# Decoder layer on one core: key squares as wide products in column groups, a reordered opening, the first context handled ahead of the maxima

## Chip, cores and metric

One Trainium2 chip, one core. The metric is the time of one execution on the device, in microseconds; lower is better.

## What is computed

A decoder layer for 8 elements of 512 tokens with 256 features: causal self attention with 16 heads of 16, cross attention of 4 heads of 64 over a context of 1601 rows of 192 features joined with the 512 tokens, and a top-2 mixture of 8 experts. The edited part belongs to the cross attention. Its keys are normalised per head by the root of their mean square:

```
xn = layernorm(x, ln_x_g, ln_x_b)            # the context
ln = layernorm(latents, ln_l_g, ln_l_b)      # the tokens
q = ln @ Wq.T
kv = concatenate([xn @ Wkv.T, ln @ Wlkv.T], axis=1)
k, v = kv[..., :INNER], kv[..., INNER:]
...
rmsnorm(t, gamma) = t / max(sqrt(sum(t*t)) * 64**-0.5, 1e-8) * gamma
attn = einsum('bhid,bhjd->bhij', rmsnorm(q) * 64**-0.5, rmsnorm(k))
```

The kernel does not scale the keys. It computes the factor of each key and head (`k_inv`) and lets ScalarE multiply the scores by it in the exp (L602).

## The kernel before

Attention and routing run in nine sections. FIRST handles the self attention of element 0. Seven BOTH sections handle the cross attention of one element (steps `l_`, `x_`, `c_v`, `r_`) together with the self attention of the next (`s_`), and load and transform the next context (`load`, `sc_`). LAST handles the cross attention of element 7. The experts follow as a second program.

Every section is one list of steps, made by `steps(kind)`: an opening written out by hand (`OPENING`), a middle in which each step has a position on a scale of cross units (`put(position, name, index)`, sorted), and a tail written out by hand (`TAIL`). All engines walk through the same list in the same order, and each does its share of a step; so a step that waits on an engine holds everything behind it on that engine. Steps with work for TensorE wait for each other by counting semaphores. `PRODUCTS` and `SCORES` say how many PSUM banks a step takes; there are two rings of four banks, `bank()` emptied by VectorE and `sbank()` by ScalarE.

The steps that matter here:

- `c_v`: values of the context from `cT`, two tiles of 128 rows a step, emptied by ScalarE.
- `s_norm`, `s_T`, `s_q`, `s_rest`, `s_parts`, `s_v`: self attention's input is normalised, turned, multiplied into queries and keys (L666, L1044), and these are split into three bf16 parts. ScalarE rounds (L561, L564), VectorE subtracts (L1048 in `s_rest`, L1051 in `s_parts`). On SyncE's queue the six parts go to DRAM (L408), and when all are there, twelve transfers lay them out in `q_stack` and `k_stack` (L413).
- `s_max` (40 steps, L715 and L728 on TensorE, L1012 on VectorE): row maxima of the scores. The first waits for the stacks. `s_maxT` (L762) turns the maxima, and two small transfers put them into `q_stack`; `s_scores` (L720, exps L586) waits for these; `s_sums` (L791) multiplies the exps with the values, four heads in four column groups; `s_head` (L800) turns the sums.
- `l_norm`, `l_T`, `l_q`, `l_k`, `l_v`: the tokens' side of the cross attention. `l_qss`, `l_qn`: squares of the queries summed (L1107, L1108, L1110), their inverse root on GpSimd (L516), and the product (L1114). `l_qT` turns them.
- `l_sq i`: ScalarE squares all 2176 keys of half `i` of the features (L570) into `xk2`, which lies in the space of `pr_x`.
- `l_ss`: TensorE sums the squares per head. There are 17 tiles of 128 keys; each is loaded as weights and multiplied by `halves` (128 x 2, ones in the rows of a head), result in two columns of one bank. In pieces of 5, 5, 5 and 2 tiles for each half (`l_ss 0` to `3` and `4` to `7`). VectorE scales the 128 x 34 sums into `k_ss` (L1123), GpSimd raises them to -1/2 (L522).
- `x_scores` (L860, ahead of it in BOTH a product of one column, L854), `x_sums` (L872): 34 units of the cross attention, exps at L602.
- `sc_stats`, `sc_norm`, `sc_T` (L826, L1098), `sc_k` (L666, L575): the next context normalised, turned into `cT`, and multiplied into the keys `xk`, eight products of up to 512 columns. In all kinds of sections `sc_norm` begins at position 19.5, behind most of `s_max`, and seven of the eight `sc_k` stand in `TAIL`.

## Time and profile before

| | us |
|---|---|
| median of 3 runs | 2188.95 |
| lowest, highest | 2175.69, 2201.05 |
| the profiled execution | 2193.86 |
| its span | 2192.1 |
| TensorE busy | 1911.4 |
| VectorE busy | 1123.5 |
| ScalarE busy | 780.6 |
| GpSimd busy | 391.1 |

The span runs from the first to the last instruction of one profiled execution, and all positions below are microseconds from its start. The profile counts each f32 product twice. Busy shares are averages over sections and stages with different limits, so a stage has to be read by its own rows: what each engine did, how long it was idle before it, and who released it.

### The profile page before, as it was taken

Reading aid. Unit: us, or ns where it says so; the run is one execution under the profiler, and the core shown is the slowest. Engines: PE = TensorE matmul, PEld = TensorE weight load, DVE = VectorE, ACT = ScalarE, POOL = GpSimd, SP = SyncE. Lnnn points to the kernel's source line nnn. Section 1 sums busy time; section 2 is a strip of 40 time slices with the busy share of each in tenths; the row PEclk is TensorE's granted clock in tenths of the full one; section 3 lists DMA queues with packets and bytes.
Section 4 is the critical chain, followed back from the end, with each engine's and each line's share of the span. In section 5 each row is a group of like instructions: output and inputs, shape, how many; then the busy total and the mean of one; then the engine's idle time right before and its main releaser. Section 6 shows DMA issues by size and latency. Waiting matters only on the chain. (4 is left out here: it accounts for less than half of the span.)

```text
span 2192.1 us, 33666 instructions
## 1 busy us (share of the span) xinstructions
PE 1911.4 (87%) x11823; PEld 1088.5 (50%) x11823; DVE 1123.5 (51%) x2376; ACT 780.6 (36%) x1210; POOL 391.1 (18%) x404
## 2 busy tenths in 40 slices
PE   3489989988999899899889998989899948999995
PEld 2146335633563365335534553455346335867764
DVE  7435764586448645855584558456843631202111
ACT  1042444255324533452445343534452713032130
POOL 1003201310141024002300230023004010312303
PEclk9589999999989999999999999999999968999998
DMA  7504200610170017001700260015000003523314
GB/s 247 54 11 92 29 2 33 112 16 2 41 117 3 2 41 119 1 2 52 108 2 1 78 83 2 20 62 68 2 11 8 1 14 112 130 86 65 92 48 105
DMA packets 101569, 113.51 MB, mean 52 GB/s; under 512 B 9216, under 2 KB 96097, under 8 KB 101256
## 3 DMA queue, kind: packets, MB, share of 16 engines
q1 hardware_dynamic: 87360, 89.17, 20.1%
q0 software_dynamic: 9984, 12.77, 3.3%
q10 hardware_dynamic: 4048, 9.29, 1.2%
q8 instruction: 102, 1.67, 0.3%
q14 instruction: 75, 0.61, 0.1%
HBM read 75.04 MB, written 42.53 MB: 54 GB/s over the span
## 5 line engine op out<-in xcount | busy, mean ns | idle before, releaser
L602 ACT ACTIVATE pr_x<-psum,key_bias,k_inv 128x512 f32<-128x512 f32 x416 | 300.2, 774 | 294.4 <-PE psum L860 283.8
L1132 DVE TENSOR_TENSOR xn_x<-xn_x,pr_x 128x1024 f32<-128x1024 f32 x240 | 292.3, 1218 | 53.0 <-ACT pr_x L602 51.2
L860 PE MATMUL psum<-qT,xk 64*64 64x512 f32 x2176 | 300.4, 622 | 2.5 <-DVE sumT_x L1137 1.6
L872 PE MATMUL psum<-pr_x,xv 64*64 64x512 f32 x2176 | 289.9, 603 | 0.0
L1012 DVE TENSOR_REDUCE nmax<-psum 128x1 f32<-128x512 f32 (+3 forms) x512 | 222.8, 484 | 72.7 <-PE psum L728 70.3
L586 ACT ACTIVATE pr_s<-psum 128x512 f32<-128x512 f32 x320 | 174.3, 607 | 211.6 <-PE psum L728 137.9
L715 PE MATMUL psum<-k_stack,q_stack 96*128 96x512 bf16 (+3 forms) x512 | 124.7, 324 | 68.0 <-DMA k_stack<-parts 37.8
L1347 PE MATMUL psum<-w,hT 128*128 128x256 f32 x768 | 166.4, 379 | 0.0
L1335 PE MATMUL psum<-xeT,w 128*128 128x384 f32 x512 | 166.4, 487 | 0.0
L480 POOL TENSOR_TENSOR inv_r<-var_r,minus_half 128x4 f32<-128x4 f32 x8 | 8.1, 1007 | 879.0 <-DVE var_r L987 879.0
L1295 ACT ACTIVATE hT<-psum,b 128x384 f32<-128x384 f32 x128 | 74.4, 581 | 237.8 <-PE psum L1335 237.8
L872 PEld LDWEIGHTS psum<-pr_x,xv 64*64 64x64 f32 x2176 | 84.3, 135 | 148.7 <-issue 147.9
L1393 DVE TENSOR_TENSOR oe<-psum,b 128x512 f32<-128x512 f32 x24 | 16.6, 691 | 275.1 <-PE psum L1347 275.1
L1347 PEld LDWEIGHTS psum<-w,hT 128*128 128x128 f32 x768 | 145.9, 190 | 20.7
L715 PEld LDWEIGHTS psum<-k_stack,q_stack 96*128 96x128 bf16 x512 | 37.9, 100 | 207.6 <-DVE nmax L1012 100.7
L1335 PEld LDWEIGHTS psum<-xeT,w 128*128 128x128 f32 x512 | 97.4, 191 | 67.1 <-issue 0.6
L602 ACT ACTIVATE pr_x<-psum,shift,k_inv 128x512 f32<-128x512 f32 x128 | 92.6, 774 | 88.4 <-PE psum L860 88.4
L579 ACT ACTIVATE xv<-psum 128x512 f32<-128x512 f32 (+1 forms) x72 | 41.3, 574 | 231.0 <-PE psum L676 231.0
L720 PE MATMUL psum<-q_stack,k_stack 97*128 97x512 bf16 (+3 forms) x512 | 117.3, 304 | 2.2 <-ACT pr_s L586 1.1
L522 POOL TENSOR_TENSOR k_inv<-k_ss,minus_half 128x34 f32<-128x34 f32 x16 | 93.4, 5835 | 101.5 <-DVE k_ss L1123 101.5
L676 PE MATMUL psum<-xwcT,cT 128*128 128x256 f32 x416 | 104.3, 408 | 5.2 <-issue 5.2
L666 PE MATMUL psum<-cT,xwcT 128*128 128x512 f32 (+1 forms) x256 | 100.9, 521 | 0.3
(220 smaller groups left out, 2596.1 us busy)
## 6 DMA issues: line engine op xcount, KB each, us to landing
w<-in_L_ffn_w SPq DMA_DIRECT2D x16, 1024.0 KB, 9.8
parts<-pr_s SPq DMA_DIRECT2D x48, 256.0 KB, 2.1
q_stack<-parts SPq DMA_DIRECT2D x48, 256.0 KB, 9.1
k_stack<-parts SPq DMA_DIRECT2D x48, 256.0 KB, 20.3
cb<-in_ctx SPq DMA_DIRECT2D x8, 1152.0 KB
xe<-expert_in SPq DMA_DIRECT2D x8, 792.0 KB, 6.4
expert_in<-xn_x ACTq DMA_DIRECT2D x12, 512.0 KB, 8.6
xn_s<-in_x SPq DMA_DIRECT2D x8, 512.0 KB, 3.8
```

Source lines behind the costliest of these rows:

```text
L586: nc.scalar.activation(pr_s[:, i % NPS, :], SX(k - 1), ACT.Exp).then_inc(s_done.sem, 1)
L602: nc.scalar.activation(pr_x[:, (2 * i + hh) % NPX, :], SX(k - 2 + hh), ACT.Exp, bias=bias, scale=k_inv[:, j * XH + h:j * XH + h + 1]).then ...
L666: last = mm(dst[:, 0:tw], w[0:cw, ch, col:col + width], src[0:cw, ch, t0:t0 + tw], start=ch == 0, stop=ch == C - 1)
L676: last = mm(dst[:, (t - t0) * D:(t - t0 + 1) * D], src[0:cw, ch, t * P:(t + 1) * P], w[0:cw, ch, col:col + D], start=ch == 0, stop=ch == C ...
L715: mm(dst[:, 0:w], qs[0:MAXROW, h, q * P:w], ks[0:MAXROW, h, 0:w], start=first, stop=False)
L720: mm(dst[:, 0:w], ks[0:MAXROW + 1, h, k * P:(k + 1) * P], qs[0:MAXROW + 1, h, k * P:S], start=first, stop=False)
L860: mm(dst[to:to + XD, :], xk[lo:lo + XD, hp, j * P + to:j * P + to + XD], qT[lo:lo + XD, hp, :], start=True, stop=True, tile_position=(lo, to),
L872: mm(SUMS[rt][to:to + XD, :], xv[lo:lo + XD, j, 2 * hp + hh, :], pr_x[lo:lo + XD, (2 * i + hh) % NPX, :], start=j == 0, stop=j == KT - 1, ...
L1012: return V.tensor_reduce(nmax[:, h, q:q + 1], src[:, at_:at_ + (q + 1) * P], AX.X, ALU.max, negate=True)
L1132: V.tensor_tensor(added, both_heads(i - 1) if j == 1 else added, both_heads(i), ALU.add).then_inc(tiles_added.sem, 1)
L1335: last = mm(A(n)[:, 0:HALF], w1[j][:, ch, hc * P:(hc + 1) * P], xeT[j][:, ch, half * HALF:(half + 1) * HALF], start=ch == 0, stop=ch == C - 1)
L1347: last = mm(dst[:, t % 2 * D:(t % 2 + 1) * D], hT[j][:, hc, t * P:(t + 1) * P], w2[j][:, hc, :], start=hc == 0, stop=hc == HC - 1)
```

## The change

1. The squares. `halves` becomes 128 x 32 (two used columns). For each half of the features, `l_ss` has two steps instead of four. The first multiplies 16 of the 17 tiles as four wide products of 512 columns, `halves` as weights at four column groups, so that a bank holds at partitions 32·up the sums of tiles 4·up to 4·up+3, and the last tile as before into a second bank. VectorE copies the first bank to `sumT_x`. The second step turns its four blocks of 98 x 128 into the second bank, and VectorE scales them into `k_ss` with two instructions. ScalarE's waits for the squares' products move to the first step's signal.
2. The opening. `s_T` stands ahead of `c_v 4`; `s_parts 0` and `1` stand ahead of `l_qss`; `c_v 5` stands ahead of `l_ss 0`; `l_v 0` stands between `l_ss 0` and `l_ss 1`; `l_qT` stands between `s_v 0` and `s_v 1`; `c_v 6` and `l_v 1` between `l_ss 2` and `l_ss 3`.
3. FIRST. `sc_stats`, `sc_norm`, `sc_T` and all eight `sc_k` get positions between the opening and `s_max 0`; the `sc_k` leave the tail. BOTH keeps its positions.

```diff
+    stats_at, norm_at, keys_at = CONTEXT_FIRST if kind == FIRST else CONTEXT
     for k in range(PIECES):
-        put(STATS_AT + 0.7 * k, "sc_stats", k)
-        put(NORM_AT + 0.7 * k, "sc_norm", k)
+        put(stats_at + 0.7 * k, "sc_stats", k)
+        put(norm_at + 0.7 * k, "sc_norm", k)
         for ch in range(C):
-            put(NORM_AT + 0.9 + 0.7 * k + 0.3 * ch, "sc_T", ch * PIECES + k)
-    put(KEYS_AT, "sc_k", 0)
+            put(norm_at + 0.9 + 0.7 * k + 0.3 * ch, "sc_T", ch * PIECES + k)
+    tail = list(TAIL)
+    keys = [("sc_k", 0)] + [step for step in tail if step[0] == "sc_k"]
+    if kind == FIRST:
+        tail = [step for step in tail if step[0] != "sc_k"]
+        for k, (name, i) in enumerate(keys):
+            put(keys_at + 0.01 * k, name, i)
+    else:
+        put(keys_at, *keys[0])
...
-STATS_AT, NORM_AT, KEYS_AT = 0.3, 19.5, 26.2
+CONTEXT, CONTEXT_FIRST = (0.3, 19.5, 26.2), (-9.0, -6.0, -1.0)
...
-OPENING = [("s_load",), ("s_stats",), ("l_stats",), ("c_v", 0), ("c_v", 1), ("c_v", 2), ("c_v", 3), ("s_norm",),
-           ("c_v", 4), ("s_T",), ("l_norm",), ("s_q", 0), ("x_base",), ("load",), ("l_T",), ("s_q", 1), ("s_rest", 0), ("l_q",),
-           ("s_rest", 1), ("l_qss",), ("l_k", 0), ("s_parts", 0), ("l_sq", 0), ("s_parts", 1), ("l_qn",), ("l_k", 1),
-           ("l_ss", 0), ("c_v", 5), ("l_ss", 1), ("l_v", 0), ("l_ss", 2), ("l_ss", 3), ("l_sq", 1), ("s_v", 0), ("s_v", 1),
-           ("l_qT",), ("l_ss", 4), ("c_v", 6), ("l_ss", 5), ("l_v", 1), ("l_ss", 6), ("l_ss", 7)]
+OPENING = [("s_load",), ("s_stats",), ("l_stats",), ("c_v", 0), ("c_v", 1), ("c_v", 2), ("c_v", 3), ("s_norm",), ("s_T",),
+           ("c_v", 4), ("l_norm",), ("s_q", 0), ("x_base",), ("load",), ("l_T",), ("s_q", 1), ("s_rest", 0), ("l_q",),
+           ("s_rest", 1), ("s_parts", 0), ("s_parts", 1), ("l_qss",), ("l_k", 0), ("l_sq", 0), ("l_qn",), ("l_k", 1),
+           ("c_v", 5), ("l_ss", 0), ("l_v", 0), ("l_ss", 1), ("l_sq", 1), ("s_v", 0), ("l_qT",), ("s_v", 1), ("l_ss", 2),
+           ("c_v", 6), ("l_v", 1), ("l_ss", 3)]
...
                     elif name == "l_ss":
-                        ch, piece = divmod(i, PIECES)
-                        if piece == 0:
-                            squares_to = bank()
+                        ch = i // 2
+                        if i % 2 == 0:
+                            squares_to, turned_to = bank(), bank()
                             pe.wait_ge(sq_ready.sem, sq_ready.of(sec.x, ch + 1))
-                        n = -(-KT // PIECES)
-                        for j in range(piece * n, min((piece + 1) * n, KT)):
-                            last = mm(squares_to[:, 2 * j:2 * j + 2], xk2[:, j * P:(j + 1) * P], halves[:],
-                                      start=True, stop=True)
-                        if piece == PIECES - 1:
+                            for up in range(KT // 4):
+                                lo = up * HEAD_ROWS
+                                mm(squares_to[lo:lo + HEAD_ROWS, :], halves[:], xk2[:, up * S:(up + 1) * S], start=True,
+                                   stop=True, tile_position=(0, lo), skip_group_check=True)
+                            mm(turned_to[:, P - 2:P], xk2[:, (KT - 1) * P:], halves[:, 0:2], start=True, stop=True
+                               ).then_inc(g_ready.sem, 1)
+                        else:
+                            pe.wait_ge(g_taken.sem, g_taken.at(sec, took[name, i] - 1))
+                            used = 3 * HEAD_ROWS + 2
+                            for t in range(4):
+                                last = turn(turned_to[:, t * P:t * P + used], sumT_x[0:used, t * P:(t + 1) * P],
+                                            ident[0:used, 0:used])
                             last.then_inc(g_ready.sem, 1)
...
-                    elif name == "l_ss" and i % PIECES == PIECES - 1:
-                        ch = i // PIECES
-                        V.tensor_scalar(k_ss[:].rearrange("p (j h) -> p j h", h=XH)[:, :, 2 * ch:2 * ch + 2],
-                                        took()[:, 0:2 * KT].rearrange("p (j h) -> p j h", h=2), 1.0 / XD,
-                                        RMS_EPS ** 2, ALU.mult, ALU.max).then_inc(g_taken.sem, 1)
+                    elif name == "l_ss" and i % 2 == 0:
+                        V.tensor_copy(sumT_x[:], took()).then_inc(g_taken.sem, 1)
+                    elif name == "l_ss":
+                        ch = i // 2
+                        src, to = took(), k_ss[:].rearrange("p (j h) -> p j h", h=XH)[:, :, 2 * ch:2 * ch + 2]
+                        V.tensor_scalar(to[:, 0:KT - 1, :].rearrange("p (up t) h -> p up t h", t=4),
+                                        src.rearrange("p (t up h) -> p up t h", t=4, h=HEAD_ROWS)[:, :, :, 0:2], 1.0 / XD,
+                                        RMS_EPS ** 2, ALU.mult, ALU.max)
+                        V.tensor_scalar(to[:, KT - 1, :], src[:, P - 2:P], 1.0 / XD, RMS_EPS ** 2, ALU.mult, ALU.max
+                                        ).then_inc(g_taken.sem, 1)
```

## Rows read from the trace of the kernel before

**Rows 1.** The page: busy us of each engine, its share and instructions

```profile
PE 1911.4 (87%) x11823; PEld 1088.5 (50%) x11823; DVE 1123.5 (51%) x2376; ACT 780.6 (36%) x1210; POOL 391.1 (18%) x404
```

**Rows 2.** Timeline of SyncE's queue: start, us, what is issued, count

```profile
204.31 3.04 SPq L413 DMA_DIRECT2D q_stack<-parts  x6
...
844.33 2.79 SPq L413 DMA_DIRECT2D q_stack<-parts  x6
...
1483.23 2.79 SPq L413 DMA_DIRECT2D q_stack<-parts  x6
```

**Rows 3.** Timeline of TensorE at the maxima: start, us, operation, idle before and releaser

```profile
237.62 0.39 PE L715 MATMUL psum<-k_stack,q_stack 96*128 96x512 bf16 x1
...
875.96 0.39 PE L715 MATMUL psum<-k_stack,q_stack 96*128 96x512 bf16 x1
...
1087.68 0.39 PE L715 MATMUL psum<-k_stack,q_stack 96*128 96x512 bf16 x1 [1.93 <-DMA k_stack<-parts]
...
1144.75 0.32 PE L762 MATMUL psum<-ident,nmax 128*128 128x128 f32 x1 [0.92 <-DVE nmax L1012]
...
1512.96 0.39 PE L715 MATMUL psum<-k_stack,q_stack 96*128 96x512 bf16 x1 [1.37 <-DMA k_stack<-parts]
...
1566.84 0.32 PE L762 MATMUL psum<-ident,nmax 128*128 128x128 f32 x1 [0.93 <-DVE nmax L1012]
```

**Rows 4.** Windows: stretch, us, TensorE busy (records), granted clock, DMA share, GB/s

```profile
846.00:848.00 2.00, 2.00 (x7) 0.50 1.16 118
...
872.00:874.00 2.00, 2.00 (x22) 1.00 0.16 14
...
1090.00:1092.00 2.00, 2.00 (x10) 0.50 0.00 0
...
120.00:124.00 4.00, 3.12 (x15) 0.50 0.38 131
```

**Rows 5.** Timeline of TensorE, fourth BOTH section, opening

```profile
822.74 3.70 PE L666 MATMUL psum<-xnT_s,w_Wq 128*128 128x512 f32 x8 [1.02 <-DVE xnT_s L1004]
...
840.91 1.28 PE L845 MATMUL psum<-halves,pr_x 128*128 128x2 f32 x10 [2.33 <-ACT pr_x L570]
...
864.97 1.09 PE L860 MATMUL psum<-qT,xk 64*64 64x512 f32 x8
```

**Rows 6.** The line of the squares' products: ns min/median/max, first and last start

```profile
L845 PE MATMUL psum<-halves,pr_x x544: 167/251/354, 200.9 to 1697.9; 128*128 128x2 f32 x182
```

**Rows 7.** Timeline of TensorE in FIRST

```profile
83.08 0.61 PE L715 MATMUL psum<-k_stack,q_stack 96*128 96x512 bf16 x1 [34.53 <-DMA k_stack<-parts]
...
124.13 0.63 PE L720 MATMUL psum<-q_stack,k_stack 97*128 97x512 bf16 x1
...
131.84 2.36 PE L791 MATMUL psum<-pr_s,v_self 128*32 128x512 f32 x32 [1.09 <-ACT pr_s L586]
...
138.30 1.96 PE L666 MATMUL psum<-cT,xwcT 128*128 128x512 f32 x4
```

**Rows 8.** Timeline of VectorE, fourth BOTH section

```profile
837.14 1.22 DVE L1107 TENSOR_TENSOR xn_x<-sent 128x1024 f32<-128x1024 f32 x1
...
843.78 1.23 DVE L1114 TENSOR_TENSOR sent<-sent,q_inv 128x1024 f32<-128x1024 f32 x1 [1.64 <-POOL q_inv L516]
```

**Rows 9.** Timeline of VectorE in FIRST

```profile
115.67 1.24 DVE L993 TENSOR_SCALAR cb<-cb,mv_c,inv_c 128x192 f32<-128x192 f32 x4
...
134.31 0.69 DVE L1075 COPY sumT_s<-psum 128x512 f32<-128x512 f32 x1 [8.67 <-PE psum L791]
```

**Rows 10.** Timeline of GpSimd, fourth BOTH section

```profile
839.91 3.84 POOL L516 TENSOR_TENSOR q_inv<-q_ss,minus_half 128x16 f32<-128x16 f32 x1 [15.67 <-DVE q_ss L1110]
```

**Rows 11.** Timeline of ScalarE, fourth BOTH section

```profile
838.84 2.02 ACT L570 ACTIVATE pr_x<-xk 128x2176 f32<-128x2176 f32 x1
```

**Rows 12.** Timeline of VectorE in LAST

```profile
1680.59 1.23 DVE L1114 TENSOR_TENSOR sent<-sent,q_inv 128x1024 f32<-128x1024 f32 x1 [3.02 <-POOL q_inv L516]
```

**Rows 13.** Timeline of TensorE in LAST

```profile
1698.09 1.95 PE L860 MATMUL psum<-qT,xk 64*64 64x512 f32 x16
```

More of the change, by code:

```diff
@@ L89, in steps @@
     put(KT - 1 + HEAD_LAG, "x_head", 0)
-    for k, step in enumerate(TAIL):
+    for k, step in enumerate(tail):
         put(100 + k, *step)
@@ L113 @@
             "s_max": 1, "s_maxT": 1, "x_T": C, "s_head": 1, "x_head": 2, "x_out": T // 2, "r_T": C, "r_logits": 1,
-            "s_sums": 1, ("l_ss", 0): 1, ("l_ss", 4): 1, "r_places": 1, "s_outT": C, "s_out": T // 2}
+            "s_sums": 1, ("l_ss", 0): 2, ("l_ss", 2): 2, "r_places": 1, "s_outT": C, "s_out": T // 2}
 SCORES = {"x_scores": 2, "s_scores": 1, "sc_k": 1, "c_v": 1, "l_k": 1, "l_v": 1}
@@ L121 @@
           "l_stats", "l_norm", "l_sq", "l_qss", "l_qn", "r_stats", "r_norm", "r_best")
-PRODUCT_SIGNALS = {**PRODUCTS, "s_sums": HEADS_UP}
+PRODUCT_SIGNALS = {**PRODUCTS, "s_sums": HEADS_UP, **{("l_ss", i): 1 for i in range(2 * C)}}
 SCORE_SIGNALS = {**SCORES, "x_scores": 2 * COL_TILES}
@@ L517, in _ @@
                                                 ).then_inc(q_powered.sem, 1)
-                    elif name == "l_ss" and i % PIECES == PIECES - 1:
-                        ch = i // PIECES
+                    elif name == "l_ss" and i % 2:
+                        ch = i // 2
                         pool.wait_ge(g_taken.sem, g_taken.at(sec, TOOK[sec.kind][name, i]))
@@ L591, in _ @@
                             act.wait_ge(kb_ready.sem, kb_ready.of(sec.x, 1))
[L592 removed]
+                            act.wait_ge(g_ready.sem, g_ready.at(sec, PRODUCED[sec.kind]["l_ss", 2 * C - 2]))
                         if j == 0:
```

8 lines of the change are left out of this document (3 added, 5 removed).

## Prediction

> **What bounds the kernel now.** I read four views in this order. The page's first part says that TensorE is busy 87% of the span [rows 1], so time can leave only where TensorE waits, works slowly or does work that can be made cheaper. The kernel's first part is nine stretches: FIRST (the first element's self attention), seven BOTH sections and LAST. Everything behind them (the experts) has no edited line and I give it nothing.
>
> Second, the queue of SyncE beside TensorE's first maxima product. The six parts are stored, then twelve transfers fill the two stacks, and s_max 0 must wait for them. Of the seven pairs of rows the first and the last are shown: first stack transfer at 204.31 and 1483.23, first L715 product at 237.62 and 1512.96 [rows 2, 3]. The distance is 33.3, 31.6, 35.0, 31.6, 30.3, 31.6 and 29.7 us, mean 31.9. In the fifth and seventh the product waits for the DMA itself (1.93 and 1.37 us [rows 3]); there the distance is 30.3 and 29.7. In the fourth the DMA share falls from about full to 0.16 in the stretch from 872 us [rows 4], 28 us after the first issue at 844.33 [rows 2], and data were usable some 1.5 us later. So **first issue + 30.0 us** is a floor under s_max 0, and today five of seven openings lie 1.6 to 5 us above it. This is the limit that decides what a shorter opening is worth.
>
> Third, the opening of the fourth BOTH section on TensorE [rows 5]: 1.02 us idle before s_q 0, 2.33 us idle before the first squares, and behind them a granted clock of 0.50 [rows 4], the 1.2 GHz level, under l_v 0. The squares themselves are 544 records of 251 ns [rows 6], 34 for each half of the features: their moving side has two columns, and the loads of 128 columns are the work. First cross product at 864.97 (one warming product at 864.88 ahead of it), s_max 0 at 875.96 [rows 3, 5]: 11.0 us of fixed work between.
>
> Fourth, FIRST: TensorE stands idle 34.5 us until the stacks have landed [rows 7], and the context's work (normalising, 26 transposes, 8 key products) comes after s_max.
>
> **The opening, part by part (fourth section's clock).** *s_T ahead of c_v 4*: c_v 4 now runs while VectorE copies s_T's result, so the 1.02 us go, and some 0.15 us appear ahead of s_T; -0.9 for all that follows. *s_parts ahead of l_qss*: l_qss is three VectorE instructions from 837.14 to s_parts 0 at 839.75 [rows 8]: 2.6 us, of which 0.15 comes back, since s_parts 1 now waits for ScalarE's s_rest 1 (about 1.1 us after VectorE's rest). Together 3.3: s_parts 1 ends at 838.8, not 842.1, and the first stack transfer is issued at 841.0, not 844.33.
>
> *Squares.* Removed: per half 17 products with their loads (34 records). Added: four wide products in column groups, one narrow, a VectorE copy, four transposes, and one small VectorE instruction more. The nearest row for the wide ones is s_sums: 16 products in four column groups, 5,120 columns, 2.3 us to the next start [rows 7]; one after another, at the 0.86 us of a 512-column product (four L666 records, two products, in about 1.8 us [rows 7]), they would be 8.6. So groups overlap 3.7 times, and four wide products cost 0.95, with the narrow one 1.1 us; bounds are 0.9 and 4 x 0.86 = 3.5. I take 1.1, because s_sums has the same shape of weights and tile positions. The transposes cost 0.5, as s_head's four of the same width do at full clock. The copy is 0.69 [rows 9].
>
> The skill has a rule against this edit: by the Trainium skill, page "TensorEngine Tiling (Array Packing)", Tiling Modes, changing the tiling mode drains TensorE, and squares would now change it twice per half. It gives no price; the s_sums row contains the same two changes, so whatever it is lies in the 2.3 us.
>
> *The new wait.* l_ss 1 waits for the copy of l_ss 0. On VectorE that copy is queued behind l_qn, which waits for GpSimd's q_inv (3.84 us [rows 10]), which waits for l_qss, now later: l_qss 838.8 to 841.4, q_inv to 845.3, l_qn (1.23 [rows 8]) to 846.6, copy to 847.4. On TensorE c_v 5 fills most of the 2.33 us; the squares of ScalarE (2.02 us from 838.84 [rows 11]) end 0.9 earlier, at 840.0; l_ss 0 to 841.1, l_v 0 to 842.9, then idle for about 4 us. From 847.4: l_ss 1 0.5, s_v 0 1.8, l_qT 1.05, s_v 1 1.8, l_ss 2 1.1, c_v 6 0.95, l_v 1 1.75, l_ss 3 0.5, together 9.45: first cross product at 856.9 against 864.97, 8 us earlier. GpSimd's inverse of the first half (5.8 us) ends at 854.4, in time. All this is at full clock; at half clock for 4 us the cross products start some 2 us later.
>
> *What it is worth.* Cross start + 11.0 is 867.9, but the stacks are ready at 841.0 + 30.0 = 871.0. s_max 0 goes there, after a wait of up to 3.1 us. Before, its mean was 844.3 + 31.9 = 876.2. So **5.2 us per section, 36.6 us for seven**, not 8: the stack transfer is late next, and a faster opening beyond that is hidden under it.
>
> *What the wait costs.* In the fifth section a wait of 1.93 us was followed by a granted clock of 0.50 [rows 4], and s_max 0 to the maxima's transposition took 1144.75 - 1087.68 = 57.1 us; in the seventh, after 1.37 us, 1566.84 - 1512.96 = 53.9 [rows 3]. A fall costs 3.2 us. Waits of 1 to 3 us now stand in every section; where the clock already falls in the 4 us gap of the opening, the wait at s_max 0 shrinks to about nothing. I take a fall at s_max 0 in 3.5 of 7 (bounds 0 and 7): +11.2, less the 3.2 that the fifth pays today: +8. BOTH sections: **-28.6**.
>
> **FIRST.** The context's work moves into the 34.5 us gap. It can begin when its inverse is there (about 59 us, GpSimd), normalising and turning takes 10 us (115.67 to 125.64 today [rows 9]), the key products 11.5 us at full clock (six of 1.76, two of 0.45), and some 2 to 4 us more because it starts at half clock: done at 82 to 84, the landing is at 83.1. The cover just suffices; if it fails, 1 us. Transposes seem not to lift the clock: from 116 to 124 TensorE was 78% busy with them at 0.50 [rows 4]. The Trainium skill, page "TensorE: Matmul & The Clock Gate", Part 4, says transposes don't count as busy for the gate; the trace agrees.
> What it saves: s_scores 0 (124.13) no longer stands behind turned context. The maxima's copy is 0.5 us earlier, and two short transfers end near 120.7: -3.4. Then the key products leave a stage that ScalarE's exps pace (0.50 us each) once they are gone: before s_sums 0 (131.84 [rows 7]) -0.3, since TensorE is cold there, before s_sums 1 -1.7, s_sums 2 -2.5, s_sums 3 -0.9, and -1.6 in the tail, where they covered copies of VectorE. Sum -10.4; with s_max started at full clock up to 2 us better, with a colder stage up to 5 worse. I take **-10**.
>
> **LAST.** No stacks to wait for, so the opening counts in full. The squares of ScalarE end at 1678.5; the copy behind l_qn (q_inv arrives at 1680.6 [rows 12]) at 1682.5; l_ss 1, l_qT, l_ss 2 (its squares at 1684.2), c_v 6, l_v 1, l_ss 3 end at 1688.7. Today the first cross product is at 1698.09 [rows 13]: **-9.4** (-5 to -10).
>
> **Sum.** -28.6 - 10 - 9.4 = -48. The profiled execution is 2193.86 us (span 2192.1), which gives 2146; the median of 2188.95 gives 2141. Forecast **2142**.
>
> **Rivals.**
> *A. A clock fall in every section.* For: the waits are longer than 1.93 us in my own timeline. Against: 1.37 us did not trigger one, and a slow opening eats the wait. -36.6 + 22.4 - 3.2 - 19.4 = -37: 2154.
> *B. The column groups don't overlap here.* +2.4 us per squares step; cross start 861.7, s_max 0 at 872.7, gain 3.5 x 7 = 24.5, little wait, LAST -4.6, FIRST -10: -39, with what the slower clock takes 2155. Against: the s_sums row.
> *C. The landing does not move with the issue.* If something other than the issue ends the transfer (the context load on the same queue, share near 1 until 832), s_max 0 gets only 876.2 - 874.3 = 1.9: 13 us, less 11 of clock, plus 19: -21: 2170. Against: seven distances near 30 where it waits, and the load is over by 832.5.
> *D. Slower.* After the wait TensorE does not come back to 2.4 GHz: in FIRST it stayed at 0.50 through the whole of s_max. A stage at half clock loses half its length; gains without penalty are 56 us, 8 per section, so it decides from 16 us at half clock per section; for the whole 54 us it would be +27 x 7 - 56 = +133: 2325. Against: the fifth section was back after some 3 us, because cross products fill the stage.
>
> **Chances.** Forecast 0.56, A 0.22, B 0.05, C 0.12, D 0.05. The range reaches from all waits without a fall (-61 and the scatter of runs, 2118) to C's edge: 2118 to 2172. A change under 1% (22 us) can't be told from none. Faster 0.85, same 0.10, slower 0.05.
>
> **What would show it.** s_max 0 in every BOTH section waiting for the stacks by 1 to 3 us, 59 us after the first c_v; L715's total wait for the DMA near 10 to 20 us; first stack issue 29.1 us after the first c_v instead of 32.4; four wide squares in about 1 us; VectorE's first squares copy right behind l_qn; TensorE's long gap in FIRST gone, s_scores 0 near 121. I am wrong if the stacks' distance of 30 changes, if the clock falls differ, or if a queue I passed over (VectorE behind l_qn in l_ss 2) holds TensorE longer.

## The result, and the profile after

| | before | changed |
|---|---|---|
| median, us | 2187.35 (4 runs, 2175.69 to 2201.05) | 2129.80 (4 runs, 2129.20 to 2140.24) |
| profiled execution, us | 2193.86 | 2129.69 |
| its span, us | 2192.1 | 2127.9 |

The ratio is 0.9732, 95% interval 0.9691 to 0.9773: 2.7% faster, 57.6 us between the medians and 64.2 us between the profiled executions. A second series of the changed kernel, among the experiments below, gave a ratio of 0.9731 and 54.2 us between the medians. The forecast was 2142 in a range of 2118 to 2172.

The first line of the page's first part, as in [rows 1]: TensorE's busy time is down by about as much as the span, and its share of it is the same.

```profile
PE 1844.0 (87%) x11503; PEld 1011.5 (48%) x11503; DVE 1139.5 (54%) x2408; ACT 778.8 (37%) x1210; POOL 385.4 (18%) x404
```

Where the 64.2 us are, is read from marks that both traces have (the first product of s_out, the first c_v, the first stack transfer, the first cross product, s_max 0, the maxima's transposition, the first s_scores). For the seven BOTH sections the numbers are means per section, from the s_out product ahead of the section to its own:

| stretch | before | changed | x7 |
|---|---|---|---|
| FIRST: start to the first c_v | 172.0 | 159.5 | -12.5 (once) |
| s_out product to first stack transfer | 36.8 | 34.0 | -19.3 |
| first stack transfer to s_max 0 | 31.9 | 29.7 | -15.5 |
| s_max 0 to the maxima's transposition | 54.3 | 55.0 | +4.7 |
| transposition to s_scores 0 | 12.5 | 12.2 | -2.0 |
| s_scores 0 to s_out | 76.6 | 75.8 | -5.6 |
| LAST: first c_v to first cross product | 41.2 | 31.2 | -10.0 (once) |
| the rest, from there to the end | 495.8 | 491.8 | -4.0 (once) |

The fifth and sixth rows and the last one (12 us together) hold no edited instruction. In both kernels a single section shows either 11.1 or 12.7 us from the transposition to s_scores 0, and 75.4 or 77.1 from there to s_out; the shorter value stands where TensorE's granted clock did not fall to 0.50 for 3.4 us. The last row is the draw of this execution: in the other traces this stretch takes 491.8 to 496.5 us, whatever the kernel. The fifth and sixth are a draw only in part. The second trace of the changed kernel has 0.8 us of their 7.7 (and a span 57.3 us shorter than before). But in the seven traces of kernels with the wide squares and the new order, the maxima in their place, the two stretches together take 87.4 to 89.0 us per section, and in the four traces that lack one of the two edits or both 89.1 to 89.8: on average 1.3 us per section, some 9 us in all, that come with the edits at a place where nothing was edited. No run isolates why.

TensorE in FIRST, the answer to [rows 7]: the gap ahead of the stacks now ends in turned context and key products, the wait for the stacks is half a microsecond, s_scores 0 has moved from 124.13 to 117.94 and waits for the maxima's two transfers alone.

```profile
60.64 4.05 PE L834 MATMUL psum<-ident,cb 128*128 128x128 f32 x16 [11.83 <-DVE cb L1008]
...
68.66 12.99 PE L674 MATMUL psum<-cT,xwcT 128*128 128x512 f32 x32
...
82.15 0.39 PE L723 MATMUL psum<-k_stack,q_stack 96*128 96x512 bf16 x1 [0.51 <-DMA k_stack<-parts]
...
117.94 0.59 PE L728 MATMUL psum<-q_stack,k_stack 97*128 97x512 bf16 x1 [4.01 <-DMA q_stack<-maxima]
...
124.61 2.36 PE L799 MATMUL psum<-pr_s,v_self 128*32 128x512 f32 x32 [0.94 <-ACT pr_s L594]
```

TensorE's clock in that stretch (columns: stretch, us, busy and records, granted clock, DMA share, GB/s). The key products lift it to full; the maxima alone, paced by VectorE, lose it again from 89 us on.

```profile
72.00:76.00 4.00, 4.00 (x15) 1.00 1.14 119
...
84.00:88.00 4.00, 2.91 (x16) 1.00 0.00 0
...
92.00:96.00 4.00, 3.65 (x15) 0.50 0.00 0
```

TensorE in the opening of the fourth BOTH section, the answer to [rows 5]. L853 are the four wide products of one half, L855 the narrow one, L861 the four transposes. The 2.33 us ahead of the squares have become 0.60; a wait of 2.96 us for the copy `sumT_x` is new, one of 0.92 us for a bank behind VectorE's v_self too, s_T waits 1.58 us for the normalised input, and s_max 0 (L723) here found its stacks: 844.44 against 875.96 in [rows 3], in a section that begins 26 us earlier.

```profile
793.15 1.09 PE L664 MATMUL psum<-ident,xn_s 128*128 128x128 f32 x8 [1.58 <-DVE xn_s L1008]
...
813.87 1.07 PE L853 MATMUL psum<-pr_x,halves 128*32 128x512 f32 x8 [0.60 <-ACT pr_x L578]
814.86 0.38 PE L855 MATMUL psum<-halves,pr_x 128*128 128x2 f32 x2
815.11 1.97 PE L684 MATMUL psum<-xwlT,xnT_x 128*128 128x256 f32 x8
820.04 0.92 PE L861 MATMUL psum<-ident,sumT_x 98*128 98x98 f32 x4 [2.96 <-DVE sumT_x L1137]
...
829.10 1.06 PE L853 MATMUL psum<-pr_x,halves 128*32 128x512 f32 x8 [0.92 <-DVE v_self L1070]
...
833.45 1.09 PE L875 MATMUL psum<-qT,xk 64*64 64x512 f32 x8
...
844.44 0.39 PE L723 MATMUL psum<-k_stack,q_stack 96*128 96x512 bf16 x1
```

The clock of the same stretch, the fourth section's from the s_out product to the first cross product, before, changed, and with the wide squares alone in the old order (columns as above):

```profile
806.77:864.97 58.20, 52.43 (x233) 0.91 0.60 110
...
780.74:833.45 52.71, 46.18 (x194) 0.94 0.61 118
...
802.68:854.41 51.73, 44.70 (x193) 0.97 0.52 112
```

Summed over the seven sections this stretch takes 400.4 us before, 68 of them at half clock, and 358.7 in the changed kernel, 20 of them at half clock. All three kernels with narrow squares spend 63 to 68 us of it at half clock; with the wide squares alone, in the old order, it is 20. So the wide squares save not only products: work at half clock takes up to twice the time, and 48 us less of it can be up to 24 of the 42 us gained here (an estimate from these windows; no run separates it).

The reason for the 2.96 us, on VectorE and GpSimd of that section, the answer to [rows 8] and [rows 10]: the copy (L1137) starts when l_qn (L1129) is through, and l_qn when q_inv has arrived.

```profile
818.16 1.23 DVE L1129 TENSOR_TENSOR sent<-sent,q_inv 128x1024 f32<-128x1024 f32 x1 [3.03 <-POOL q_inv L524]
819.31 0.68 DVE L1137 COPY sumT_x<-psum 128x512 f32<-128x512 f32 x1
```

```profile
815.22 2.91 POOL L524 TENSOR_TENSOR q_inv<-q_ss,minus_half 128x16 f32<-128x16 f32 x1 [16.94 <-DVE q_ss L1125]
```

TensorE's waits, summed over the sections from 180 to 1620 us (engine, line, for whom, total, times, longest). The stacks are waited for six times, where before it was twice [rows 3]. In the second trace of the changed kernel it is six times too, but 3.9 us in all.

```profile
PE psum L861 <- DVE sumT_x L1137: 20.7, 7, 3.0
PE psum L723 <- DMA k_stack<-parts: 10.0, 6, 3.4
```

### The profile page after: what moved, and what is told of

It reads as the page before. It is cut to its first block and busy times, and to the rows that moved or that the text cites. A ratio compares the mean times of both kernels' runs of the same rounds, so it can differ in the third digit from the quotient of the medians.

```text
span 2127.9 us, 33083 instructions
## 1 busy us (share of the span) xinstructions
PE 1844.0 (87%) x11503; PEld 1011.5 (48%) x11503; DVE 1139.5 (54%) x2408; ACT 778.8 (37%) x1210; POOL 385.4 (18%) x404
## 3 DMA queue, kind: packets, MB, share of 16 engines
q1 hardware_dynamic: 87360, 89.17, 20.5%
## 5 line engine op out<-in xcount | busy, mean ns | idle before, releaser
L723 PE MATMUL psum<-k_stack,q_stack 96*128 96x512 bf16 (+3 forms) x512 | 123.0, 320 | 42.2 <-DVE nmax L1027 27.0
L1367 PEld LDWEIGHTS psum<-w,hT 128*128 128x128 f32 x768 | 145.9, 190 | 20.7
L723 PEld LDWEIGHTS psum<-k_stack,q_stack 96*128 96x128 bf16 x512 | 37.8, 99 | 181.7 <-DVE nmax L1027 99.7
L587 ACT ACTIVATE xv<-psum 128x512 f32<-128x512 f32 (+1 forms) x72 | 41.2, 572 | 221.1 <-PE psum L684 221.1
L684 PE MATMUL psum<-xwcT,cT 128*128 128x256 f32 x416 | 96.1, 382 | 5.7 <-issue 5.6
```

Source lines behind the costliest of these rows:

```text
L684: last = mm(dst[:, (t - t0) * D:(t - t0 + 1) * D], src[0:cw, ch, t * P:(t + 1) * P], w[0:cw, ch, col:col + D], start=ch == 0, stop=ch == C ...
L723: mm(dst[:, 0:w], qs[0:MAXROW, h, q * P:w], ks[0:MAXROW, h, 0:w], start=first, stop=False)
L1367: last = mm(dst[:, t % 2 * D:(t % 2 + 1) * D], hT[j][:, hc, t * P:(t + 1) * P], w2[j][:, hc, :], start=hc == 0, stop=hc == HC - 1)
```

## Experiments

Medians below stand beside runs of the kernel before on the same chip: 2183.75 us for the first four kernels, 2187.53 for the next four, 2187.98 for the last four. The changed kernel itself was run again with the last four. Kernels of different groups are better compared by their ratios; most have intervals of 0.003 to 0.005 (7 to 11 us) to either side.

**FIRST put back** (squares and opening new).

```diff
-    stats_at, norm_at, keys_at = CONTEXT_FIRST if kind == FIRST else CONTEXT
+    stats_at, norm_at, keys_at = CONTEXT
...
-    if kind == FIRST:
+    if False:
```

> The changed kernel with FIRST's context work put back behind s_max and its key products back in the tail; squares and opening stay new. Theory (three parts that add up): FIRST costs again what it gave, 12.5 us in the changed kernel's trace (first c_v at 159.5 against 172.0), and nothing else moves: first c_v near 172, seven BOTH sections and LAST as in the changed kernel, time 2129.8 + 12.5 = 2142. Rival (the early start of FIRST was mostly the clock's luck, or the sections behind it depend on it): less than 6 us, 2136 or below.

Measured: 2142.42 (2139.40 to 2145.32), ratio 0.9818 (0.9788 to 0.9848). First c_v at 172.3, then as in the changed kernel. FIRST's part is worth 12.6 us by the medians and 19 by the ratios, but with narrow squares (next run and the last one) 7 us by the medians and nothing by the ratios (0.9898 with it, 0.9885 without). So whole executions don't fix its size. The traces do better: the first product of s_out stands at 155.8 to 160.1 us, mean 157.2, in the ten with the new FIRST, and at 166.2 to 168.8, mean 167.8, in the four with the old one: 10.5 us.

**Narrow squares in the new order** (new FIRST; the diff is against the changed kernel, and the code of `l_ss`, which is that of the kernel before, is left out).

```diff
...
-           ("c_v", 5), ("l_ss", 0), ("l_v", 0), ("l_ss", 1), ("l_sq", 1), ("s_v", 0), ("l_qT",), ("s_v", 1), ("l_ss", 2),
-           ("c_v", 6), ("l_v", 1), ("l_ss", 3)]
+           ("c_v", 5), ("l_ss", 0), ("l_ss", 1), ("l_v", 0), ("l_ss", 2), ("l_ss", 3), ("l_sq", 1), ("s_v", 0), ("l_qT",), ("s_v", 1), ("l_ss", 4), ("l_ss", 5),
+           ("c_v", 6), ("l_v", 1), ("l_ss", 6), ("l_ss", 7)]
...
```

> The changed kernel with the narrow squares of before (17 products of two columns for each half, one bank) in the places of the wide ones; new opening order, new FIRST. Theory (the stacks are the floor, first issue + 30 us): squares cost TensorE some 3 us more per half, the low activity brings the 1.2 GHz level back, cross start moves from 46.7 to 51 to 53 us after the first c_v, s_max 0 from 59.2 to 62 to 64, LAST by 6 to 10: together 20 + 8, 2150 to 2170. Rival (the squares were hidden behind the stacks' floor, the order gave the gain): s_max 0 stays at 59 to 60, only LAST loses: 2136 to 2142.

Measured: 2161.23 (2148.59 to 2165.28), 0.9898 (0.9850 to 0.9946). From the first stack transfer to the first cross product 19.9 us instead of 17.2, no wait for the stacks at all, s_max 0 at 30.9 instead of 29.7 behind the transfer, LAST 8.4 us later. With narrow squares TensorE is late in every section, as the theory had it, but by less: first cross product 49.2 us behind the first c_v (expected 51 to 53), s_max 0 at 60.2 (expected 62 to 64). The seven BOTH sections are 14 us longer than in the changed kernel's trace, and 1.0 us per section of that is s_max 0's.

**Parts late** (s_parts behind l_qss).

```diff
-           ("s_rest", 1), ("s_parts", 0), ("s_parts", 1), ("l_qss",), ("l_k", 0), ("l_sq", 0), ("l_qn",), ("l_k", 1),
+           ("s_rest", 1), ("l_qss",), ("l_k", 0), ("s_parts", 0), ("l_sq", 0), ("s_parts", 1), ("l_qn",), ("l_k", 1),
```

> The changed kernel with s_parts 0 and 1 back behind l_qss, as before, all else new. Theory (floor at first issue + 30 us): the issue moves 2.4 us later, and so does s_max 0 in every BOTH section, from 59.2 to about 61.5; longer waits for the DMA (20 us and more in all instead of 10.5), some clock falls more: 7 x 2.4 = 17 us and up to 10 for the clock, 2147 to 2157. l_qn comes 2.4 us earlier, which gains nothing. Rival (TensorE's own work sets the opening): l_qn's earlier end shortens it by 2 us, 2116 to 2130.

Measured: 2160.17 (2147.10 to 2167.73), 0.9897 (0.9845 to 0.9949), just above the expected 2147 to 2157: 30 us between the medians, from moving two VectorE instructions of 1.2 us. The first stack transfer comes 2.6 us later, 36.6 us behind s_out's product instead of 34.0. The first cross product follows 12.4 us behind it instead of 17.2, so it starts earlier, at 49.0 us from s_out instead of 51.2, and TensorE waits for the stacks in all seven sections, 5.0 us each:

```profile
PE psum L723 <- DMA k_stack<-parts: 35.2, 7, 6.2
```

The stage behind the wait takes 56.7 us instead of 55.0. But s_max 0 is not 2.6 us later: the stacks were there 28.5 us behind the issue instead of 29.7, so it is 1.4 (65.1 us from s_out's product instead of 63.7). Together with the stage behind, the BOTH sections are 17 us longer in the trace. The other 10 us between the two traces stand where this edit moves nothing (4 in FIRST, 2 in LAST, 5 behind it), so the 30 us are more than the two instructions can be shown to cost.

The same run tells why GpSimd's power was slow before: with the subtractions beside it again, q_inv takes 3.84 us in all seven sections, as before the change, and 2.91 in LAST, where VectorE does nothing beside it.

```profile
820.08 3.84 POOL L524 TENSOR_TENSOR q_inv<-q_ss,minus_half 128x16 f32<-128x16 f32 x1 [14.68 <-DVE q_ss L1125]
```

**Wide squares alone** (old FIRST; the opening's order is that of the kernel before, with the wide squares in the places of the narrow ones; the diff is against the kernel before, without the new code of `l_ss`).

```diff
...
-           ("l_ss", 0), ("c_v", 5), ("l_ss", 1), ("l_v", 0), ("l_ss", 2), ("l_ss", 3), ("l_sq", 1), ("s_v", 0), ("s_v", 1),
-           ("l_qT",), ("l_ss", 4), ("c_v", 6), ("l_ss", 5), ("l_v", 1), ("l_ss", 6), ("l_ss", 7)]
+           ("l_ss", 0), ("c_v", 5), ("l_v", 0), ("l_ss", 1), ("l_sq", 1), ("s_v", 0), ("s_v", 1),
+           ("l_qT",), ("l_ss", 2), ("c_v", 6), ("l_v", 1), ("l_ss", 3)]
...
```

> The kernel before with the wide squares alone: old order of the opening (the pieces' places merged), old FIRST. Theory (floor): the first issue stays at 32.4 us after the first c_v, so s_max 0 can't be earlier than 62.4 against a mean of 64.25 before, 13 us for seven sections, some more where a clock fall is missing, less where a wait brings one; LAST gives 6 to 9: 2187 - 20 = 2167. Rival (squares are what the change is worth): cross start 6 us earlier counts in full, 7 x 6 + 9 = 51, 2136.

Measured: 2177.84 (10 runs, 2162.86 to 2186.68), 0.9962 (0.9928 to 0.9997). The squares shorten the way to the first cross product by 6.9 us per section (13.5 against 20.4 behind the stack transfer), 48 us in all, and the kernel gains 6 to 10, a third to a half of the 20 that were expected. The trace shows where they went: 20.5 us into waits for the stacks (23.8 us instead of 3.3), so that s_max 0 is 27 us earlier in all, and 18 of these 27 are lost again in the stage behind it, 56.9 us instead of 54.3. With 6 us by which the other stretches are longer, the seven BOTH sections gain 3 us and LAST, which waits for no stacks, gains 9. The floor itself was lower than expected: s_max 0 comes 60.3 us behind the first c_v, not 62.4, since the stacks were there 28.0 us behind the issue. In its second section the wait and TensorE's clock behind it, in stretches of 2 us (columns as above):

```profile
439.96 0.61 PE L723 MATMUL psum<-k_stack,q_stack 96*128 96x512 bf16 x1 [4.47 <-DMA k_stack<-parts]
```

```profile
438.00:440.00 2.00, 0.04 (x1) 0.66 0.20 20
440.00:442.00 2.00, 2.00 (x9) 0.50 0.00 0
442.00:444.00 2.00, 2.00 (x16) 0.50 0.00 0
444.00:446.00 2.00, 2.00 (x17) 0.63 0.00 0
446.00:448.00 2.00, 2.00 (x19) 1.00 0.00 0
```

The clock falls during the wait of 4.5 us, and TensorE begins the maxima at half clock and stays there for some 5 us. This was so in general. Of the 77 openings in the eleven traces with the maxima in their place, all had the full clock in the 6 us before the wait. Behind waits of 3.4 us and more it was at 0.50 in all 18; behind waits of 2.0 to 3.0 us in 7 of 9; behind 1.93 us once; and in none of the other 49, 28 of them without a wait. The stage of the maxima takes 54.3 us on average where there was no wait, and 56.6 behind the 18 long ones.

**Maxima one cross unit later** in BOTH.

```diff
-MAX_AT, MAX_PACE = 3.5, 0.4
+MAX_AT, MAX_PACE = 4.5, 0.4
```

> The changed kernel with the maxima one cross unit later in the BOTH sections (MAX_AT 4.5 instead of 3.5), nothing else. Theory (TensorE stands waiting for the stacks, 10.5 us in seven waits of the trace, and such waits bring the 1.2 GHz level, 4.7 us more in the stage of the maxima than before): one more cross unit of about 2 us fills the wait; waits for the DMA fall from 10.5 to under 2 us, falls of the clock with them: 2129.8 - 8 to 15 = 2115 to 2122. Rival (the room between the maxima and the scores is needed: later maxima only push the transposition and the two short transfers behind them): the wait moves to the first s_scores, 2127 to 2135.

Measured: 2130.81 (6 runs, 2127.41 to 2135.18), 0.9740 (0.9706 to 0.9775): no gain, though the waits for the stacks are gone but one:

```profile
PE psum L723 <- DMA k_stack<-parts: 1.1, 1, 1.1
```

The expected 8 to 15 us failed. With the unit ahead of it, s_max 0 comes 30.6 us behind the transfer, later than the 29.7 of the changed kernel: now TensorE's opening is the bound, with its wait behind l_qn (20.7 us in seven waits, unchanged). Two limits lay within 2 us of each other, and only one was moved.

**l_qn behind the copy.**

```diff
-           ("s_rest", 1), ("s_parts", 0), ("s_parts", 1), ("l_qss",), ("l_k", 0), ("l_sq", 0), ("l_qn",), ("l_k", 1),
-           ("c_v", 5), ("l_ss", 0), ("l_v", 0), ("l_ss", 1), ("l_sq", 1), ("s_v", 0), ("l_qT",), ("s_v", 1), ("l_ss", 2),
+           ("s_rest", 1), ("s_parts", 0), ("s_parts", 1), ("l_qss",), ("l_k", 0), ("l_sq", 0), ("l_k", 1),
+           ("c_v", 5), ("l_ss", 0), ("l_qn",), ("l_v", 0), ("l_ss", 1), ("l_sq", 1), ("s_v", 0), ("l_qT",), ("s_v", 1), ("l_ss", 2),
```

> The changed kernel with l_qn behind l_ss 0 in the opening, so that VectorE's copy of the squares no longer stands behind the wait for GpSimd's inverse of the queries' squares. Theory (floor): TensorE's wait ahead of the turned squares (20.7 us in seven waits) goes, cross start comes 3 us earlier, but s_max 0 stays at first issue + 30 and waits for the stacks longer, 25 us and more in all; falls of the clock as many or more; LAST gains 2 to 3: 2124 to 2134. Rival (TensorE's opening sets the time): 3 us in eight sections, 2106 to 2112.

Measured: 2139.80 (6 runs, 2133.53 to 2149.25), 0.9790 (0.9753 to 0.9828). This is the other limit alone, and it missed the expected 2124 to 2134. The copy starts as soon as the squares are there (820.19, while l_qn starts at 823.06, behind q_inv), and all seven sections need 13.4 us to the first cross product, 3.8 less than before the edit.

```profile
820.19 0.69 DVE L1137 COPY sumT_x<-psum 128x512 f32<-128x512 f32 x1
823.06 1.23 DVE L1129 TENSOR_TENSOR sent<-sent,q_inv 128x1024 f32<-128x1024 f32 x1 [2.18 <-POOL q_inv L524]
```

But of these 27 us in all, 19 go into longer waits for the stacks (29.0 us instead of 10.0):

```profile
PE psum L723 <- DMA k_stack<-parts: 29.0, 7, 5.6
```

The stage behind is 56.0 instead of 55.0 us, which takes the rest. The kernel's median is 6 to 10 us above the changed kernel's two, though the ratios' intervals overlap: no gain, and a loss is not shown. LAST came out 1.6 us later, not 2 to 3 earlier. The 1.6 us need not be the edit's: they come with a spell of 3.4 us at half clock early in LAST, and two other runs whose edits move nothing in LAST (parts late, s_T back) show the same spell and the same 1.6 us.

**Both** (l_qn behind, maxima one unit later).

```diff
-MAX_AT, MAX_PACE = 3.5, 0.4
+MAX_AT, MAX_PACE = 4.5, 0.4
...
-           ("s_rest", 1), ("s_parts", 0), ("s_parts", 1), ("l_qss",), ("l_k", 0), ("l_sq", 0), ("l_qn",), ("l_k", 1),
-           ("c_v", 5), ("l_ss", 0), ("l_v", 0), ("l_ss", 1), ("l_sq", 1), ("s_v", 0), ("l_qT",), ("s_v", 1), ("l_ss", 2),
+           ("s_rest", 1), ("s_parts", 0), ("s_parts", 1), ("l_qss",), ("l_k", 0), ("l_sq", 0), ("l_k", 1),
+           ("c_v", 5), ("l_ss", 0), ("l_qn",), ("l_v", 0), ("l_ss", 1), ("l_sq", 1), ("s_v", 0), ("l_qT",), ("s_v", 1), ("l_ss", 2),
```

> Both: l_qn behind l_ss 0, and the maxima one cross unit later. Theory: alone the shorter opening is hidden under the stacks' transfer; with a cross unit of 2 us ahead of the maxima part of it counts: s_max 0's unit count is one higher, so its floor lies one unit deeper in the work, 2 us for seven sections, plus fewer falls of the clock, plus LAST: 2105 to 2118, the fastest of all. Rival (as in the run with the later maxima alone): no faster than 2124.

Measured: 2125.19 (6 runs, 2118.24 to 2138.46), 0.9722 (0.9683 to 0.9760). s_max 0 at 28.6 us behind the transfer, with 15.3 us of waits left. The expected 2105 to 2118 failed, and the rival's "no faster than 2124" came nearer. The median is the lowest of these four, but not outside the scatter.

**Wide products twice.**

```diff
-                            for up in range(KT // 4):
+                            for up in [*range(KT // 4)] * 2:
```

> The changed kernel with the four wide products of the squares issued twice, same result. It measures a pass of four products in column groups, and what TensorE time in the opening is worth. Theory: a pass takes 1.0 us; 2 us per section are hidden under the wait for the stacks or the wait ahead of the turned squares; only LAST and the sections without a wait lose: +2 to 6, 2132 to 2136. Rival A (TensorE's opening sets the time): 8 x 2 = 16, 2146. Rival B (column groups run one after another when nothing else is in flight): a pass takes 3.5 us, +30 and more.

Measured: 2136.05 (2131.04 to 2137.77), 0.9756 (0.9711 to 0.9801).

```profile
809.00 1.92 PE L853 MATMUL psum<-pr_x,halves 128*32 128x512 f32 x16 [0.60 <-ACT pr_x L578]
815.18 0.92 PE L861 MATMUL psum<-ident,sumT_x 98*128 98x98 f32 x4 [2.10 <-DVE sumT_x L1137]
```

Sixteen records end 0.85 us later than eight: a pass of four products in column groups takes 0.85 us, what one product of 512 columns takes (0.86 us from one l_k product's start to the next), so the groups overlap fully. Of the 1.7 us per section BOTH shows nothing (29.3 us to s_max 0; the wait for the copy shrank from 2.96 to 2.10), LAST shows 2.0.

**The changed kernel again**, as the measure for the next three.

> The changed kernel once more, unchanged, as the measure for the three runs beside it: 2130, with a wait for the stacks in most BOTH sections and 10 to 15 us of such waits in all. Anything outside 2126 to 2136 would mean that the runs of other calls can't be held against each other to better than that.

Measured: 2133.75 (6 runs, 2128.38 to 2136.58), 0.9731 (0.9700 to 0.9763). The time is as expected, but the waits for the stacks are 3.9 us in six sections, not 10 to 15. Two executions of the same kernel thus differ by 6 us in these waits, and a single trace gives their size only roughly.

**l_qn behind, maxima two units later**: the kernel of "Both" with one number changed.

```diff
-MAX_AT, MAX_PACE = 4.5, 0.4
+MAX_AT, MAX_PACE = 5.5, 0.4
```

> l_qn behind l_ss 0, and the maxima two cross units later (MAX_AT 5.5) in BOTH. Two things were found to cover each other: the stacks' transfer, and TensorE's opening with its wait behind l_qn. With the shorter opening s_max 0 still waited 16.4 us in all with one unit ahead of it. Theory: a second unit of 2.0 us takes 12 to 14 us of these waits away, and the clock falls that they bring; the room between the maxima and the scores still has 8 us: 2108 to 2118. Rival (the maxima's transposition, its two transfers and the first s_scores become the next wait): waits for the maxima's row appear in BOTH, 2120 to 2132.

Measured: 2119.84 (6 runs, 2109.53 to 2131.64), 0.9664 (0.9630 to 0.9699). It beats both kernels: 13.9 us under the changed one beside it (the intervals just don't touch), 68 us under the one before. Its lead over one unit, 0.9664 against 0.9722, lies inside the intervals. The median lies between the theory's range (2108 to 2118) and the rival's (2120 to 2132), so neither is confirmed. The profiled execution was its slowest (2131.64), so its trace can't say where the gain over one unit comes from. It does show the rival's wait in every section, small, for the maxima's transfers:

```profile
PE psum L723 <- DMA k_stack<-parts: 11.8, 6, 2.1
PE psum L728 <- DMA q_stack<-maxima: 5.5, 7, 1.0
```

**s_T back behind c_v 4.**

```diff
-OPENING = [("s_load",), ("s_stats",), ("l_stats",), ("c_v", 0), ("c_v", 1), ("c_v", 2), ("c_v", 3), ("s_norm",), ("s_T",),
-           ("c_v", 4), ("l_norm",), ("s_q", 0), ("x_base",), ("load",), ("l_T",), ("s_q", 1), ("s_rest", 0), ("l_q",),
+OPENING = [("s_load",), ("s_stats",), ("l_stats",), ("c_v", 0), ("c_v", 1), ("c_v", 2), ("c_v", 3), ("s_norm",),
+           ("c_v", 4), ("s_T",), ("l_norm",), ("s_q", 0), ("x_base",), ("load",), ("l_T",), ("s_q", 1), ("s_rest", 0), ("l_q",),
```

> The changed kernel with s_T back behind c_v 4. The prediction counted 0.9 us per section for s_T's place. In the changed trace the first stack transfer comes 34.3 us after the product of s_out in every section, whatever TensorE did in between: VectorE's way to the normalised input sets it. Theory: s_T's place is worth 0 to 0.4 us per section, the wait of s_T for VectorE (4 us in three sections) goes and TensorE's 1.0 us ahead of s_q comes back: 2128 to 2134. Rival (the prediction's term): 7 x 0.9 = 6 us and more with the clock, 2136 to 2142.

Measured: 2142.22 (6 runs, 2128.38 to 2146.09), 0.9766 (0.9727 to 0.9805). In the trace the first stack transfer comes 34.7 us behind s_out's product instead of 34.0 and 34.2 in the changed kernel's two, 0.5 to 0.7 us per section. That is between the theory and the prediction's 0.9. The median is 8 us above the changed kernel beside it, nearer the rival, but the intervals overlap: open.

**The order alone**: the kernel before with the new order of the opening, its narrow squares in places near the wide ones' (s_T, c_v 5, l_v 0, l_qT and s_v 1 stand as in the changed kernel too; those lines are left out).

```diff
...
-           ("s_rest", 1), ("l_qss",), ("l_k", 0), ("s_parts", 0), ("l_sq", 0), ("s_parts", 1), ("l_qn",), ("l_k", 1),
+           ("s_rest", 1), ("s_parts", 0), ("s_parts", 1), ("l_qss",), ("l_k", 0), ("l_sq", 0), ("l_qn",), ("l_k", 1),
...
```

> The kernel before with the new order of the opening alone: narrow squares in the wide ones' places, old FIRST. Theory (the parts don't add up: stacks earlier and squares shorter need each other): 2161.2 (narrow squares, new FIRST) + 12.6 (FIRST) = 2174, some 10 us under the kernel before; with 6 for the squares alone the two would give 16, and together they give some 41. Rival (they add up): order alone gives 35, 2149.

Measured: 2168.02 (2160.20 to 2169.78), 0.9885 (0.9842 to 0.9927). So, in ratios to the kernel before: squares alone 0.9962, order alone 0.9885, both 0.9818, FIRST on top 0.9732. Between the first three: -8, -25 and -40 us. The first two add up to 33; the 7 us by which both together exceed it are inside the intervals. The expectation put the order at 10 us; it is 25. The squares give more with the order (15 us without FIRST, 31 to 36 with it) than without (8), as the theory had it, but at some 10 us of uncertainty for each of these differences only the pair 31 to 36 against 8 is clear of the scatter. The BOTH sections of the traces say the same: 212.1 us on average before, 211.7 with the squares alone, 209.2 with the order alone, 206.1 to 207.2 with both. At s_max 0 itself there is no such gain of one from the other: it comes 68.7 us behind s_out's product before, 65.0 with the squares alone, 65.8 with the order alone, 63.4 to 63.7 with both. What the squares alone lose, they lose behind it, in the stage that follows the waits.

## Why the prediction was right

**The floor.** The prediction's main step was that s_max 0 can't come before the first stack transfer + 30.0 us, so that of 8 us of shorter opening only 5.2 count. Measured: first cross product 46.7 us behind the first c_v (predicted 44.9), s_max 0 at 59.2 (predicted 59.1), mean gain 5.03 us per section on these marks (predicted 5.2). The runs that moved one side of it alone show it: later parts cost time while TensorE was early, earlier cross products by l_qn's move brought nothing, squares alone brought 8 of 48, with 20.5 us more of waits and 18 us more in the stage behind them. The distance itself was less fixed than the prediction's 30.0: where TensorE waited, it was 28.8 to 30.6 in the changed kernel and 26.7 to 30.5 in the other runs. By the landing of the last transfer, read in every BOTH section, it was 29.5 on average in the changed kernel and 30.2 before. What varies it no run shows, so the hit of 59.2 on 59.1 has some luck in it.

The first cross product, predicted at 44.9, stood at 44.8 and 45.3 in the two sections without a fall of the clock in the opening, and at 45.9 to 49.1 in the other five. There too two errors covered each other: the copy was through 1.3 to 1.8 us earlier than forecast in those two, and the 9.45 us of work behind it took 11.1, with a wait for v_self's bank in it that the sum did not have.

**Waits and the clock.** "Waits of 1 to 3 us in every section", 10 to 20 us in all: 0 to 3.45 us, 10.0 in six sections, and 3.9 in the second trace. As forecast, a fall of the clock in the opening eats the wait: the two sections without one waited 3.45 and 2.50 us, the five with one 0.8 on average. Clock falls at s_max 0 were put at 3.5 of seven, 3.2 us each: +11.2, less the 3.2 paid before: +8. There were three, behind the waits of 3.45, 2.06 and 2.50 us. The count was about right; the price was too high. In these sections the stage took 1.5, 1.6 and 3.1 us more than 53.9, another 1.6 stands in a section whose clock fell only later in the stage, and with 3.2 no longer paid the stage measured +4.7 (+2.8 in the second trace). Over all runs this stage mostly takes 53.9 us, or some 1.6 or 3.2 more. So rival A's mechanism is real and costs some 2 to 3 us per section once the wait is long; here it was shorter than forecast.

**The opening's terms.** s_parts ahead of l_qss and s_T ahead of c_v 4 were given 3.3 us; measured from s_out's product, 2.75. Parts late gives 2.6 for the first, and s_T's place 0.5 to 0.7 for the second. The changed trace suggests why the term for s_T was too high: s_T waits for the normalised input in three sections (1.48, 1.58 and 0.91 us), and the distance from s_out's product to the transfer is 34.3 to 34.4 us in six of seven, whatever c_v does, so VectorE's way to that input seems to set it.

**The squares.** Four wide products with the narrow one were given 1.1 us: L853 and L855 take 1.24 us from first start to the next product. Rival B (no overlap, 3.5 us) is excluded by the run with the products issued twice. The Trainium skill, page "TensorEngine Tiling (Array Packing)", Key Properties, says that a change of the tiling mode drains TensorE. Behind the wide products there is little room for it: the narrow product's first record (814.86) starts 0.99 us behind the first wide one (813.87), 0.14 us more than one pass of 0.85 us. Ahead of them it would lie inside the 0.60 us wait. Nothing here separates it. What the prediction did not name is the clock: it read the 0.50 behind the narrow squares, and its new timeline at full clock gains by that, but no term says how much; 48 of the openings' 68 us at half clock are gone.

**The new wait.** Predicted: idle for about 4 us behind l_qn, first half's copy at 846.6 to 847.4. Measured: 2.96 us in every section. The mis-sized term is q_inv: 3.84 us in [rows 10], 2.91 now. The prediction kept the 3.84 though its own edit took the subtractions away from beside it; the run with the parts late, which puts them back, has the 3.84 again in all seven sections. The Trainium skill, page "SBUF — State Buffer", "Who interferes with whom", says that a VectorE operation with two SBUF inputs and a GpSimd operation that reads SBUF exclude each other; the 0.93 us agree, since s_parts ran beside the slower one, and beside the copy of the squares, whose one input is in PSUM, q_inv took 2.91 us (in the run with l_qn behind the copy). Not predicted was the 0.92 us wait of l_ss 2 for v_self's bank; the prediction named VectorE's queue at l_ss 2 as a place to look.

**FIRST.** Predicted -10, measured -12.5 in this trace. By its own steps: s_scores 0 -3.4 for leaving the turned context, measured -3.8 (8.3 to 4.5 us behind the maxima's transposition); -0.3, -1.7, -2.5, -0.9, -1.6 for the four quarters and the tail, measured -1.0, -1.3, -1.7, -0.9, -1.5. The rest is what the sum left out or offered as a bonus: the stacks were used 0.9 us earlier, and s_max began at full clock, -1.4. This bonus was a draw: in the second trace of the changed kernel the maxima of FIRST gain 0.3 us and FIRST 11.0 in all, and over all traces the new FIRST gives 10.5. The term of 10 was right. The cover (key products done at 82 to 84) held: they end at 81.6, the stacks are there at 82.15.

**LAST.** -9.4 predicted, -10.0 measured. Its opening before had 10.2 us at half clock and has none now, so up to half of this gain is the clock's.

**Sum.** BOTH -28.6 predicted, -37.7 in the trace, of which -35 is the floor's step, +4.7 the clock behind the waits, and -7.7 stands in the two unedited stages, for which the prediction had nothing. In the second trace it is -34.7: -36.8, +2.8 and -0.8. The medians, 57.6 and 54.2 us apart against 48 forecast, put the miss at 6 to 10 us. It lies in the clock term and in those two stages; FIRST and LAST were right. Rival C (the landing does not move with the issue) would have given s_max 0 1.9 us per section and is excluded by the 5.03. But the landing did not move one for one: in the run with the parts late it followed 1.4 of 2.6 us. Rival D (no return to 2.4 GHz) appears only in FIRST's s_max.

## What to carry to other kernels

When two chains meet at one wait, price a shorter chain against the arrival of the other one, section by section: here 48 us of matrix work saved were worth 8 until the new order, above all two VectorE instructions moved ahead of unrelated ones, let the DMA start 2.75 us earlier; both together were worth 40. And when a wait goes or comes, look for what meets it on the other side: filling the waits for the stacks gained nothing, shortening the opening gained nothing, and the two edits together with one more cross unit had the lowest median. Read the clock of a stage as well as its products: with the narrow squares the seven openings had 63 to 68 us at half clock, with the wide ones 31 or less.

## What the runs showed of the hardware

Four f32 products in four column groups took 0.85 us per pass, as one of 512 columns does alone. A GpSimd power of 128 x 16 took 2.91 us alone and 3.84 beside VectorE's subtractions, before, and again when a run put them back beside it. TensorE's granted clock stood at 0.50, the 1.2 GHz level, after all 18 waits of 3.4 us and more ahead of the maxima, and behind lesser gaps too: in the run with FIRST put back one BOTH section without any wait for the stacks still shows such a spell 48 us behind s_max 0, where the columns are as above:

```profile
481.00:483.00 2.00, 1.56 (x11) 0.67 0.00 0
483.00:485.00 2.00, 2.00 (x16) 0.50 0.00 0
485.00:487.00 2.00, 2.00 (x17) 0.98 0.00 0
```

Twelve transfers of 256 KB behind the same start had landed after 26.4 to 31.5 us in the BOTH sections of all fourteen traces, though the sections of the five traces read for it moved the same 3.15 MB meanwhile; this stays open.
